# Maxima as exponential biases in three attentions of an eight-core kernel

### What is the reference?

```python
def _L0_xattn_ref(x1, x2, x2_mask, Wq, Wk, Wv, Wo, bo):
    q = (x1 @ Wq.T).reshape(b, s1, H, HD).transpose(0, 2, 1, 3)
...
    dots = jnp.einsum('bhqd,bhkd->bhqk', q, k) / jnp.sqrt(jnp.asarray(HD, x1.dtype))
    dots = dots * x2_mask[:, None, None, :]
    causal = jnp.tril(jnp.ones((s1, s2), dtype=dots.dtype))
    dots = dots * causal
    attn = jax.nn.softmax(dots, axis=-1)
    out = jnp.einsum('bhqk,bhkd->bhqd', attn, v)
    y = out.transpose(0, 2, 1, 3).reshape(b, s1, d)
    return y @ Wo.T + bo
```

### What was edited?

VectorE no longer subtracts the maxima. It multiplies the 128x8 maxima of a half by minus the scale (in layer 0 in the operation that also applies the floor), and ScalarE takes eight exponentials of 128 columns straight from PSUM, each with one head's maximum as its bias. In ScalarE's list the first half's exponentials now stand ahead of the turned input and the heads.

```diff
--- before.py
+++ after.py
@@ -717,11 +717,16 @@
 
             def exponentiate(b, half):
                 act.wait_ge(S["less_ready"], 2 * M(b) + half + 1)
-                cols = exps[:, half * 8 * P:(half + 1) * 8 * P]
-                act.activation(cols, cols, ACT.Exp, scale=SCALE).then_inc(S["ex_ready"], 1)
+                wait(act, S["t_done"], 2 * M(b))
+                for i in range(8 * half, 8 * half + 8):
+                    ins = act.activation(exps[:, i * P:(i + 1) * P], ps[:, i // 4, i % 4 * P:(i % 4 + 1) * P], ACT.Exp,
+                                         bias=nm[:, b % 2, i:i + 1], scale=SCALE)
+                ins.then_inc(S["ex_ready"], 1)
 
             def step(b, s):
                 o = 1 - s
+                if exists(b):
+                    exponentiate(b, 0)
                 if exists(b + 1):
                     act.wait_ge(S["xT_done"], NB * st + b + 2)
                     wait(act, S["v_done"], N(b))
@@ -737,12 +742,11 @@
                     wait(act, S["h_turned"], N(b) - 1)
                     act.copy(headT[:, :], ps[:, 7, :]).then_inc(S["hT_ready"], 1)
                 if exists(b):
-                    exponentiate(b, 0)
                     exponentiate(b, 1)
                     if a == 0:
                         wait(act, S["on_ready"], b - 1)
                         act.activation(e0[:, s, :].rearrange("q (t g p) -> q g t p", t=2, g=4),
-                                       nm[:, s, :].rearrange("q (g t p) -> q g t p", t=2, g=4), ACT.Exp, scale=-SCALE)\
+                                       nm[:, s, :].rearrange("q (g t p) -> q g t p", t=2, g=4), ACT.Exp)\
                            .then_inc(S["e0_ready"], 1)
                 if exists(b + 1):
                     act.wait_ge(S["qk_done"], N(b) + 2)
@@ -798,10 +802,9 @@
                         dve.tensor_reduce(most, scores, AX.X, ALU.max).then_inc(S["max_done"], 1)
                         dve.wait_ge(S["max_done"], n)
                         if a == 0:
-                            dve.tensor_scalar(most, most, floor[:, :], None, ALU.max).then_inc(S["nm_ready"], 1)
-                            dve.wait_ge(S["nm_ready"], 2 * b + half + 1)
-                        dve.tensor_tensor(exps[:, half * 8 * P:(half + 1) * 8 * P].rearrange("p (i n) -> p i n", n=P),
-                                          scores, bc(most, P, 2), ALU.subtract).then_inc(S["less_ready"], 1)
+                            dve.tensor_scalar(most, most, floor[:, :], -SCALE, ALU.max, ALU.mult).then_inc(S["less_ready"], 1)
+                        else:
+                            dve.tensor_scalar(most, most, -SCALE, None, ALU.mult).then_inc(S["less_ready"], 1)
                 if exists(b - 1):
                     normalise(b - 1, o)
                 if exists(b + 1):
```

### Where does the old version spend its time?

How to read it: one execution, slowest core, us unless ns; L and a number is a source line. 1 busy time by engine, 2 the same in 40 slices (tenths; PEclk the granted TensorE clock), 3 DMA queues, 4 the chain that set the end, 5 groups by cost and what they waited for, 6 DMA issues and landing times.

```text
span 799.0 us, 16051 instructions; the slowest of 8 cores (782.2 to 799.0 us)
## 1 busy us (share of the span) xinstructions
PE 651.6 (82%) x6466; PEld 462.7 (58%) x6474; DVE 420.5 (53%) x981; ACT 275.8 (35%) x517; POOL 200.4 (25%) x307
## 2 busy tenths in 40 slices
PE   2999986999996899889999866799985895665665
PEld 2787763577774476777877544677763542222223
DVE  2579876558786410566777568456674141111112
ACT  1254451235552313354545211346652231111110
POOL 2001112311773302243334123011002432111111
PEclk9699997569998799999999979899997698557677
DMA  8940000000011000000000059000001999999981
GB/s 254 328 163 1 2 1 0 1 1 2 1 37 71 1 0 1 1 2 2 3 2 3 3 177 328 23 2 1 2 2 62 283 319 352 348 346 344 349 304 58
DMA packets 11608, 83.47 MB, mean 104 GB/s; under 512 B 3328, under 2 KB 4608, under 8 KB 6784
## 3 DMA queue, kind: packets, MB, share of 16 engines
q1 hardware_dynamic: 7952, 80.88, 30.2%
q0 software_dynamic: 2560, 1.06, 0.5%
q10 hardware_dynamic: 1024, 0.53, 0.2%
HBM read 79.82 MB, written 1.05 MB: 101 GB/s over the span
## 4 chain that ended last, share of the span: by engine, by line
PE 48%; DMA 17%; issue 15%; DVE 10%; ACT 7%; POOL 3%; SPq 1%; another core or an unknown queue 0%; DVEq 0%; POOLq 0%; ACTq 0%
DMA weights_early<-in_experts 9%; DMA expert_slot<-in_experts 6%; PE ps L628 4%; PE ps L592 4%; PE ps L1498 4%; PE ps L932 4%; PE ps L1509 3%; PE ps L636 3%; PE ps L960 2%; PE ps L624 2%; ACT wide L1053 2%; PE ps L878 2%; PE ps L1730 2%; PE ps L1711 2%; PE ps L646 2%
## 5 line engine op out<-in xcount | busy, mean ns | idle before, releaser
L288 POOL TENSOR_TENSOR veps<-mv,const 128x1 f32<-128x1 f32 x64 | 15.1, 236 | 326.0 <-DVE mv L283 325.1
L798 DVE TENSOR_REDUCE nm<-ps 128x8 f32<-128x1024 f32 x48 | 58.5, 1220 | 30.1 <-PE ps L628 29.7
L1812 DVE COPY o_part<-ps 128x256 f32<-128x256 f32 x32 | 13.6, 424 | 115.4 <-PE ps L1730 115.4
L628 PEld LDWEIGHTS ps<-kT,qm 32*128 32x128 f32 x768 | 50.1, 199 | 21.8 <-issue 21.8
L1679 POOL DMA_DIRECT2D o_all<-o_part x64 | 32.1, 506 | 122.2 <-DVE o_part L1812 122.2
L628 PE MATMUL ps<-kT,qm 32*128 32x128 f32 x768 | 59.8, 297 | 0.0
L803 DVE TENSOR_TENSOR probs<-ps,nm 128x1024 f32<-128x1024 f32 x48 | 58.8, 1224 | 1.7
L636 PE MATMUL ps<-const,probs 128*128 128x128 f32 x384 | 52.8, 284 | 3.8 <-ACT probs L721 3.7
L721 ACT ACTIVATE probs<-probs 128x1024 f32<-128x1024 f32 x48 | 49.6, 1057 | 15.2 <-DVE probs L803 15.2
L636 PEld LDWEIGHTS ps<-const,probs 128*128 128x128 f32 x384 | 45.9, 147 | 7.7 <-ACT probs L721 6.1
L772 ACT COPY probs<-ps 128x1024 f32<-128x1024 f32 x48 | 47.5, 1029 | 6.3 <-PE ps L636 5.8
(11 more groups left out here) (253 smaller groups left out, 1412.1 us busy)
## 6 DMA issues: line engine op xcount, KB each, us to landing
weights_early<-in_experts SPq DMA_DIRECT2D x12, 2048.0 KB, 28.1
expert_slot<-in_experts SPq DMA_DIRECT2D x8, 2048.0 KB, 40.4
wide<-in_experts SPq DMA_DIRECT2D x3, 2048.0 KB, 33.7
weights_mid<-in_experts SPq DMA_DIRECT2D x3, 2048.0 KB, 36.8
after_slot<-in_experts SPq DMA_DIRECT2D x3, 2048.0 KB, 40.6
groups_slot<-in_experts SPq DMA_DIRECT2D x3, 2048.0 KB, 44.3
weights_early<-in_weights SPq DMA_DIRECT2D x1, 2377.5 KB, 28.4
weights_early<-in_weights SPq DMA_DIRECT2D x1, 2180.0 KB, 20.4
```

The source lines that it names most:

```text
L628: last = pe.matmul(ps[:, g, j * P:(j + 1) * P], qm[rows, s, j % 2, j // 2, :], kT[rows, s, j // 2 % KEY_TILES[a], :], start=False, stop=Tr ...
L798: dve.tensor_reduce(most, scores, AX.X, ALU.max).then_inc(S["max_done"], 1)
```

### What were the times without the change?

| what | value |
|---|---|
| time, median of 3 runs | 803.03 us (798.01 to 805.24) |
| the profiled execution's own time | 800.78 us |
| its span on the slowest core | 799.0 us |
| TensorE matmul busy | 651.6 us (82%) |
| VectorE busy | 420.5 us (53%) |
| ScalarE busy | 275.8 us (35%) |
| TensorE's share of the chain that ended last | 48% |
| VectorE's and ScalarE's shares of that chain | 10% and 7% |
| subtractions, line 803 | 48 of 1,224 ns |
| exponentials, line 721 | 48 of 1,057 ns |

### Faster or slower?

Slower: a run takes 3.7% more time than it did.

The kernel after takes 831.62 us (median of 4 runs, 830.73 to 832.77) against 802.75 us: 1.0368 times the kernel before, 95% interval 1.0317 to 1.0419. It is 29 us slower; the prediction was 812 us.

What follows compares the result with a forecast made beforehand. Steps were bounded by scores waiting for ScalarE's copy of turned probabilities, in the first two attentions also by VectorE side work. 24 steps at 0.4 to 0.7 us, minus little at the ends, gave +9 us: 812 us, range 798 to 824.

Steps and rivals of the forecast that it cites:

- VectorE loses two subtractions and gains two products, which saves about 2 us of its time: Each attention step: two VectorE subtractions of 1.22 us go, two products like the 0.23 us one come, saving about 2 us.
- little at the ends: Small unsized amount taken off the sum of 24 steps at 0.4 to 0.7 us, giving +9 us.
- Short exponentials: ScalarE, each step: two 1,024-column exponentials, 2.01 us together, become sixteen of 128, one every 0.25 us, about 4 us.
- Second attention: Behind VectorE's side work, a 4.8 us chain becomes product, eight exponentials, two copies and eight exponentials, 5.4 us.
- First attention: Turned input waits behind exponentials on ScalarE and holds up the query projection: about 0.4 us.
- After the last reduction: The expert stream behind the attention steps starts later by as much as they lose, +9 us.
- The strongest other way: Short exponentials issued every 0.2 us: ScalarE's chain shortens 0.8 us a step, VectorE's relief shows, time ends near 797 us.

### Why was the prediction wrong?

The prediction had the kernel 9 us slower, at 812 us, and its range ended at 824 us. The direction was right, the size was not.

The main cause of the measured time is a collision that the prediction did not see. It counted the new products on VectorE at 0.23 us each, as the like operation of the first attention had shown. In the second attention five of them stand still for 3.4 to 4.0 us instead, until a pass of GpSimd over 2,048 columns (4.5 us, rounding of weights) has ended: 17.6 us in all. Two runs show that this is the cause. With the product in another form of instruction (scalar_tensor_tensor instead of tensor_scalar) that also reads an operand from PSUM, values and order as they were, no product took over 0.17 us and the kernel took 817.9 instead of 831.6 us, inside the range. With the product added to the old kernel, its result unused, the old kernel went from 801.2 to 817.7 us. So of the 29 us, 14 are the collision.

The step that failed is therefore "VectorE loses two subtractions and gains two products, which saves about 2 us of its time". The subtraction was long but read its scores from PSUM, and it took its 1.22 to 1.23 us inside GpSimd's passes as well as outside; the product is short, but it is a tensor_scalar that reads and writes SBUF alone. An operation's busy time elsewhere was taken as its price here, without a look at what ran beside it. The trace of the old kernel had the sign. Timeline of the kernel before, second attention:

```profile
209.06 0.40 DVE L298 TENSOR_SCALAR xn<-x_all,mv,rstd 128x256 f32<-128x256 f32 x1
...
210.95 4.56 POOL L486 TENSOR_TENSOR weights_early<-wide,weights_early 128x2048 f32<-128x2048 f32 x1
211.61 1.23 DVE L803 TENSOR_TENSOR probs<-ps,nm 128x1024 f32<-128x1024 f32 x1
...
215.59 4.58 POOL L490 TENSOR_TENSOR weights_early<-weights_early,expert_slot 128x2048 f32<-128x2048 f32 x1
...
218.97 1.35 DVE L298 TENSOR_SCALAR xn<-x_all,mv,rstd 128x256 f32<-128x256 f32 x1
```

The normalisation, an operation of the same kind from SBUF to SBUF, took 0.40 us before a pass and 1.35 us when it began inside one (GpSimd was in a pass from 215.59 to 220.17), while the subtraction at 211.61, inside the pass from 210.95 to 215.51, took its usual 1.23 us. The Trainium skill, "SBUF — State Buffer", section "Who interferes with whom", says that VectorE and GpSimd share one pair of SBUF ports as an exclusive lock: a tensor_scalar between SBUF operands can take it and whichever comes second waits for the whole instruction of the other, while an operation with at most one SBUF input outside the two-port modes does not contend. The traces agree where they show it: a product with SBUF operands alone took up to 3.98 us, and one with a second operand from PSUM 0.16 us.

Without the collision the kernel loses about 16.6 us (817.9 against 801.2 us), where 9 were forecast. The forecast's own terms, 0.4, 0.6 and 0.4 us a step in the three attentions over eight steps each, make 11.2 us; the forecast took off "little at the ends" and said 9. With ScalarE's new order alone (first half's exponentials ahead of the turned input and the heads) the old kernel took 811.6 us: about 10 of the 16.6 us. Term by term:

- Short exponentials: forecast one every 0.25 us, measured so (eight take 2.18 us). The third attention took 85.6 us, and 84.5 without the collision, against 84.0, where 3 us of loss were forecast: the step there was 11.4 us, not 11.6.
- Second attention: forecast 0.6 us a step, about 5 us, by a longer chain of exponentials and copies on ScalarE. Measured without the collision: 86.0 against 80.4 us. The size came out by luck. The old kernel with the new order alone, subtraction and long exponentials kept, had 86.7 us there. What both have in common is that TensorE waits for the turned input there: 8.0 us in all without the collision and 7.7 us with the order alone, 0.5 us in the old kernel (slowest cores).
- First attention: forecast 0.4 us a step, because the turned input waits behind exponentials. Measured 91.2 against 86.8 us, about 0.6 us a step over seven intervals. The mechanism was right and the size somewhat low. The order by itself costs as much: the old kernel with the new order alone had 92.3 us there.
- After the last reduction: forecast that the stream of expert weights, loaded for the layer behind, starts later and loses nothing more. It took 207 us instead of 201, with and without the collision. About 3.3 us of it lie ahead of the stream: from the last reduction to the stream's first load of weights it was 18.5 to 18.7 us on the cores of the old kernel and 21.9 to 22.1 us after. There the heads now wait behind eight exponentials, TensorE is idle for 2.82 us on the slowest core, and its granted clock is 0.58 over the next 6.8 us (1.00 at that place in the old kernel); eight matmuls that turn probabilities take 1.92 us instead of 1.09. Without the collision, the two cores that kept 1.04 to 1.09 us there needed 19.6 and 19.7 us, the other six 21.9 to 22.1. From there to the end it was 182.0 to 185.5 us before and 183.1 to 187.0 us after (185.5 and 185.6 us on the slowest cores); whether the change has a part in that stays open.

Order and exponentials can't be added up, either. The new order costs the old kernel 10 us, but with the short exponentials and with no product held up, going back to the old order made the kernel 21 us slower still (838.9 us): then sixteen exponentials, 4.25 us in a row, all stand behind the heads. Over the whole kernel, a subtraction and one long exponential were cheaper than the product and the short ones in either order, by 6.2 us in the new one (817.9 against 811.6 us).

The strongest other way, exponentials every 0.2 us and 797 us, did not come about: the interval was 0.25 us.

### What carries over to other kernels?

Before a short VectorE operation is put on the path, ask what GpSimd does in that stage and where the operands lie: a tensor_scalar of 8 columns from SBUF to SBUF waited up to 4 us for a pass of GpSimd to end, and the same product as a scalar_tensor_tensor with one operand in PSUM did not wait. A busy time from another stage is not the price in this one; look for operations of the same kind whose longest duration is far over their median. And an order that hides a long chain on one engine delays what used to be done in that engine's idle time: price both.

### What did the runs show of the hardware?

- A VectorE product of 128x8 from SBUF to SBUF, 0.17 us alone, took up to 3.98 us (in the old kernel with the product added, 4.00 us) and ended with GpSimd's pass; the same product with a second operand in PSUM took 0.161 to 0.164 us in all 32 cases. GpSimd's passes took 4.5 us either way. In all six kernels, on all eight cores, every tensor_scalar from SBUF to SBUF that began inside such a pass took at least 0.80 us (medians elsewhere 0.17 and 0.41 us), and no operation with an operand in PSUM took more than a few ns longer there than elsewhere. It goes the other way too: in the kernel after, two GpSimd operations on one column, 0.19 and 0.55 us in most cases, took 1.1 and 1.5 to 1.6 us beside VectorE's tensor_scalar passes over 2,048 columns.
- The stall reached TensorE, and its clock. Windows of the kernel after, slowest core: stretch, its length, busy time of the engines (instructions), then the granted clock, the DMA share and GB/s.

```profile
205.00:210.00 5.00, 5.00 (x61) 3.58 (x63) 4.29 (x8) 0.78 (x1) 2.85 (x3) 1.00 0.01 3
211.00:216.80 5.80, 0.00 (x0) 0.00 (x0) 4.63 (x3) 2.43 (x10) 3.31 (x1) 0.72 0.00 0
216.80:219.00 2.20, 2.14 (x10) 2.14 (x11) 0.00 (x0) 2.20 (x10) 0.00 (x0) 0.50 0.00 0
221.00:223.00 2.00, 2.00 (x18) 1.92 (x17) 0.42 (x1) 1.52 (x2) 0.00 (x0) 1.00 0.00 0
```

TensorE was busy at the full clock (2.4 GHz), idle from 211.0 to 216.8, and then worked at 0.50 (1.2 GHz), where the eight matmuls of the query projection took 2.07 us; in the third attention, at the full clock, they took 1.16 us. From 221 on the clock was full again. So a stall of 3.57 us on VectorE also cost TensorE time after it was over. How much of the 13.8 us that the collision costs is this was not separated. The order alone can do the same: in the old kernel with the new order, TensorE waited 2.21 us for the turned input in the first attention, and in the next 4.4 us its granted clock was 0.61.
